# Building an expert router's list of rows by slot with one-hot products instead of indirect transfers

### Which function is being tuned?

```python
x = _layernorm(hidden_states, ln_gamma, ln_beta)
tokens = x.reshape(-1, D)
logits = tokens @ router_w                      # (8192, 8)
probs = jax.nn.softmax(logits, axis=-1)
topw, topi = jax.lax.top_k(probs, 2)
topw = topw / jnp.sum(topw, axis=-1, keepdims=True)
gates = jnp.zeros((T, 8)).at[jnp.arange(T)[:, None], topi].set(topw)
h = jax.nn.silu(jnp.einsum('td,edf->etf', tokens, w1))
y = jnp.einsum('etf,efd->etd', h, w2)
out = jnp.einsum('te,etd->td', gates, y)
return residual + out.reshape(Bz, Sz, D)
```

### Which lines change?

For every pair, VectorE splits its slot number into a place on 128 partitions (`places[:, n, 1]`) and one of 160 columns (`places[:, n, 0]`). For each of the 128 sets of 128 pairs it makes two tiles of unit rows: `of_row` (128 x 128), a one at the pair's partition, and `of_column` (128 x 160), the pair's result row plus one at its column. TensorE multiplies the two and adds up all 128 products in one PSUM tile, which then holds, by slot, the row plus one, or zero for an empty slot. Eight pairs of tiles are kept in turn. The DRAM list, its first filling, its indirect writes, its load and its turning are gone. `tokens` and `results` are derived from the sum at the end with eight operations instead of six, and the owner of each group is computed behind the unit rows instead of during the transfers.

```diff
-                sp.dma_start(slot_rows.rearrange("(p k) a -> p (k a)", p=P), empty_rows).then_inc(list_in, 16)
-                sp.wait_ge(scattered, 16 * 2 * TILES)
-                sp.dma_start(listed[:, :, :], slot_rows.rearrange("(c i p) a -> i c (p a)", c=2, p=P)).then_inc(list_in, 16)
...
-                pe.wait_ge(list_in, 32)
-                pe.wait_ge(slots_ready, 2)
-                for c in range(2):
-                    last = pe.transpose(ranks[:, P * c:P * c + NT // 2], listed[:, c, :], idn[0:NT // 2, 0:NT // 2])
-                last.then_inc(ranked, 1)
+                for i in range(2 * TILES):
+                    pe.wait_ge(marked, 2 * i + 2)
+                    pe.matmul(ranks[:, 0:NT], of_row[:, i % ONE_HOT, :], of_column[:, i % ONE_HOT, :],
+                              start=(i == 0), stop=(i == 2 * TILES - 1)).then_inc(listed, 1)
...
                 for n in range(2):
                     step(dve.tensor_tensor(equal[:, :, :], masks[n][:, :, :], place[:, :, :], ALU.mult))
                     step(dve.tensor_reduce(slots_f[:, :], equal[:, :, :], AX.X, ALU.add))
-                    dve.tensor_copy(slots[:, n, :], slots_f[:, :]).then_inc(slots_ready, 1)
-                    dve.wait_ge(slots_ready, n + 1)
+                    column = places[:, n, 0, :]
+                    step(dve.tensor_scalar(column, slots_f[:, :], 1.0 / P, -(P - 1) / (2.0 * P), ALU.mult, ALU.add))
+                    step(dve.tensor_scalar(column, column, TO_INTEGER, None, ALU.add))
+                    step(dve.tensor_scalar(column, column, -TO_INTEGER, None, ALU.add))
+                    step(dve.scalar_tensor_tensor(places[:, n, 1, :], column, float(-P), slots_f[:, :], ALU.mult, ALU.add))
+
+                for i in range(2 * TILES):
+                    n, t = i // TILES, i % TILES
+                    if i >= ONE_HOT:
+                        dve.wait_ge(listed, i - ONE_HOT + 1)
+                    dve.tensor_scalar(of_row[:, i % ONE_HOT, :], columns[:, 0:P], places[:, n, 1, t:t + 1], None, ALU.is_equal).then_inc(marked, 1)
+                    dve.tensor_scalar(of_column[:, i % ONE_HOT, :], columns, places[:, n, 0, t:t + 1], result_rows[:, i:i + 1],
+                                      ALU.is_equal, ALU.mult).then_inc(marked, 1)
...
-                dve.wait_ge(ranked, 2)
...
+                dve.wait_ge(listed, 2 * TILES)
+                step(dve.tensor_scalar(rows[:, :], ranks[:, 0:NT], -1.0, None, ALU.add))
+                chain(dve.tensor_scalar(filled[:, :], rows[:, :], 0.0, None, ALU.is_ge))
+                step(dve.tensor_scalar(second[:, :], rows[:, :], float(TOKENS), float(-TOKENS), ALU.is_ge, ALU.mult))
+                step(dve.tensor_tensor(second[:, :], rows[:, :], second[:, :], ALU.add))
+                chain(dve.tensor_tensor(tokens[:, :], second[:, :], filled[:, :], ALU.mult))
+
+                step(dve.tensor_tensor(rows[:, :], rows[:, :], empty_rows, ALU.subtract))
+                step(dve.tensor_tensor(rows[:, :], rows[:, :], filled[:, :], ALU.mult))
+                chain(dve.tensor_tensor(results[:, :], rows[:, :], empty_rows, ALU.add))
-
-            @block.gpsimd
-            def _(pool):
-                pool.wait_ge(list_in, 16)
-                pool.wait_ge(known_in, 16)
-                for n in range(2):
-                    pool.wait_ge(slots_ready, n + 1)
-                    for t in range(TILES):
-                        pool.indirect_dma_start(slot_rows[:, :], bass.IndirectOffsetOnAxis(ap=slots[:, n, t:t + 1].bitcast(U32), axis=0),
-                                                result_rows[:, n * TILES + t:n * TILES + t + 1], None).then_inc(scattered, 16)
```

More of the change, by code:

```diff
@@ L2422, in experts_stage @@
     y_rows = nc.dram_tensor("y_rows", (2 * TOKENS + SLOTS, D), F32).ap()
-    slot_rows = nc.dram_tensor("slot_rows", (SLOTS, 1), F32).ap()
     with ExitStack() as stage:
@@ L2446, in experts_stage @@
             turned_norm(nc, "moe_norm", H, idn, xT, twice=True, gamma_beta=gamma_beta, store_to=x_rows)
-            route(nc, xT, router, idn, const["routing"], gates, tokens, results, group_expert, slot_rows, E)
+            route(nc, xT, router, idn, const["routing"], gates, tokens, results, group_expert, E)
         slot_products(nc, idn, gamma_beta, w1, w2, hidden, tokens, results, group_expert, x_rows, y_rows)
@@ L2696, in _, with route @@
                 act.wait_ge(stored, 16 * GROUPS)
-def route(nc, xT, router, idn, routing, gates, tokens, results, group_expert, slot_rows, E):
+def route(nc, xT, router, idn, routing, gates, tokens, results, group_expert, E):
     NT = SLOTS // P
     MAXG = GROUPS
+    ONE_HOT = 8
+    TO_INTEGER = 1.5 * 2.0 ** 23
     with ExitStack() as part:
@@ L2726, in route @@
         slots_f = pt.sb("slots_f", [P, TILES])
[L2727 to L2731, removed]
+        places = pt.sb("places", [P, 2, 2, TILES])
+        of_row = pt.sb("of_row", [P, ONE_HOT, P])
+        of_column = pt.sb("of_column", [P, ONE_HOT, NT])
+        rows = pt.sb("rows", [P, NT])
+        second = pt.sb("second", [P, NT])
+        filled = pt.sb("filled", [P, NT])
         product = pt.ps("product", [E, 2, SEQ])
@@ L2739, in route @@
         views = []
-        for width in (2 * TILES, NT, E * MAXG, SLOT_GROUPS, TILES * E, P, P):
+        for width in (2 * TILES, NT, NT, E * MAXG, SLOT_GROUPS, TILES * E, P, P):
             views.append(known[:, at:at + width])
             at += width
-        result_rows, empty_rows, firsts, group_numbers, number, before, ones = views
+        result_rows, empty_rows, columns, firsts, group_numbers, number, before, ones = views
         number = number.rearrange("p (t e) -> p t e", e=E)
@@ L2748, in route @@
         own, exp_ready, exp_done = pt.sem("own"), pt.sem("exp_ready"), pt.sem("exp_done")
-        masks_ready, ranked, slots_ready, list_in = pt.sem("masks_ready"), pt.sem("ranked"), pt.sem("slots_ready"), pt.sem("list_in")
-        scattered = pt.sem("scattered")
+        masks_ready, ranked = pt.sem("masks_ready"), pt.sem("ranked")
+        marked, listed = pt.sem("marked"), pt.sem("listed")
         def wide(x):
@@ L2964, in constants @@
     routing = [
-        r[:, None] + P * np.arange(2 * TILES)[None, :],
-        2 * TOKENS + np.arange(SLOTS).reshape(P, SLOTS // P),
+        r[:, None] + P * np.arange(2 * TILES)[None, :] + 1,
+        2 * TOKENS + np.arange(SLOTS).reshape(SLOTS // P, P).T,
+        alike(np.arange(SLOTS // P)),
         alike(np.tile(np.arange(GROUPS) * GROUP_ROWS, 8)),
```

### What does the profiler show before the change?

How to read it: one execution, slowest core, us unless ns; L and a number is a source line. 1 busy time by engine, 2 the same in 40 slices (tenths; PEclk the granted TensorE clock), 3 DMA queues, 4 the chain that set the end, 5 groups by cost and what they waited for, 6 DMA issues and landing times. The chain is left out here.

```text
span 5107.4 us, 72143 instructions
## 1 busy us (share of the span) xinstructions
PE 4093.7 (80%) x20268; PEld 2049.9 (40%) x20268; DVE 2827.9 (55%) x4896; ACT 2135.7 (42%) x4456; POOL 1237.9 (24%) x1426
## 2 busy tenths in 40 slices
PE   4669999886699998949888797999994407999992
PEld 2323333332233333432666465444442104667662
DVE  3978888649788886461444231777778401111113
ACT  2536666525366665231666221566652101111110
POOL 6730000007300000020222000222222274444430
PEclk8879999998799999965999898999996658999996
DMA  6632222105422221000010101544440003433345
GB/s 82 182 114 77 79 77 76 41 1 171 122 79 75 79 78 42 0 7 2 9 40 25 34 0 28 100 84 84 84 84 31 24 0 86 105 108 98 103 103 162
DMA packets 412753, 354.93 MB, mean 69 GB/s; under 512 B 68157, under 2 KB 370192, under 8 KB 412624
## 3 DMA queue, kind: packets, MB, share of 16 engines
q1 hardware_dynamic: 381648, 309.24, 23.3%
q0 software_dynamic: 22528, 37.85, 3.6%
q10 hardware_dynamic: 8448, 6.29, 0.4%
HBM read 246.46 MB, written 105.55 MB: 69 GB/s over the span
## 5 line engine op out<-in xcount | busy, mean ns | idle before, releaser
L796 DVE TENSOR_REDUCE att_neg_max<-att_s_ps 128x1 f32<-128x512 f32 x1536 | 995.2, 685 | 198.5 <-PE att_s_ps L610 191.3
L738 ACT ACTIVATE att_probs<-att_st_ps 128x1024 f32<-128x1024 f32 x768 | 750.0, 1016 | 407.2 <-PE att_st_ps L673 407.1
L610 PE MATMUL att_s_ps<-main_H 96*128 96x512 bf16 x1536 | 557.5, 396 | 96.8 <-DVE att_neg_max L796 61.5
L673 PE MATMUL att_st_ps<-main_H 99*128 99x512 bf16 x1536 | 461.3, 383 | 14.2 <-DMA main_H<-att_max_rows 6.7
L2571 PE MATMUL slots_hid_ps<-slots_xT,slots_w 96*128 96x512 f32 x960 | 419.3, 593 | 0.0
L654 PE MATMUL att_o_ps<-att_probs,att_v_sb 128*32 128x512 f32 x3072 | 410.9, 607 | 1.4 <-ACT att_probs L738 1.4
L2608 ACT ACTIVATE slots_hid<-slots_hid_ps 128x512 f32<-128x512 f32 x240 | 143.3, 597 | 616.4 <-PE slots_hid_ps L2571 616.4
L610 PEld LDWEIGHTS att_s_ps<-main_H 96*128 96x128 bf16 x1536 | 132.9, 97 | 609.7 <-DVE att_neg_max L796 506.2
L2582 PE MATMUL slots_out_ps<-slots_w,slots_hid 128*128 128x192 f32 x1920 | 318.7, 326 | 1.3 <-DVE slots_y L2632 1.3
L771 POOL CAST att_max_parts<-att_neg_max 128x16 bf16<-128x16 f32 x96 | 18.8, 196 | 1217.4 <-DVE att_neg_max L796 1217.4
L2582 PEld LDWEIGHTS slots_out_ps<-slots_w,slots_hid 128*128 128x128 f32 x1920 | 311.1, 190 | 2.0 <-issue 2.0
(11 more groups left out here) (309 smaller groups left out, 7024.4 us busy)
## 6 DMA issues: line engine op xcount, KB each, us to landing
slots_w<-in_L_ffn_w_dram SPq DMA_DIRECT2D x80, 576.0 KB, 5.2
main_H<-q_parts SPq DMA_DIRECT2D x576, 64.0 KB, 2.2
main_H<-k_parts SPq DMA_DIRECT2D x576, 64.0 KB, 2.2
sets_v_rep<-v_rows SPq DMA_DIRECT2D x256, 128.0 KB, 4.6
v_rows<-proj_v_sb SPq DMA_DIRECT2D x96, 256.0 KB, 3.1
att_v_sb<-v_rows SPq DMA_DIRECT2D x96, 256.0 KB, 2.8
q_parts<-main_H SPq DMA_DIRECT2D x96, 192.0 KB, 2.3
k_parts<-main_H SPq DMA_DIRECT2D x96, 192.0 KB, 2.6
```

What stands on the lines that cost most here:

```text
L610: pe.matmul(s_ps[:, m % 2, :], q_sb[0:96, s, h, P * q:P * q + P], k_sb[0:96, s, h, :], start=True, stop=True).then_inc(s_done, 1)
L673: last = pe.matmul(st_ps[:, h, :], k_sb[0:ROWS, s, h, P * t:P * t + P], q_sb[0:ROWS, s, h, :], start=True, stop=True)
L738: act.activation(probs[:, t % 2, 2 * half:2 * half + 2, :], st_ps[:, 2 * half:2 * half + 2, :], ACT.Exp, scale=SCALE).then_inc(exp_done, 1)
L796: dve.tensor_reduce(neg_max[:, s % 2, h, q:q + 1], s_ps[:, m % 2, :], AX.X, ALU.max, negate=True).then_inc(s_read, 1)
```

### How long did it take before?

| what | value |
|---|---|
| time, median of 3 runs | 5107.8 us (5101.65 to 5117.0) |
| profiled execution: its own time | 5109.22 us |
| profiled execution: span of the trace | 5107.4 us |
| TensorE busy, share of the span | 4093.7 us, 80% |
| VectorE busy | 2827.9 us, 55% |
| ScalarE busy | 2135.7 us, 42% |
| GpSimd busy | 1237.9 us, 24% |

### Faster or slower?

Change in run time: -2.1%.

The kernel after the change takes 4998.66 us, the median of four runs (4994.14 to 5001.0), beside 5104.73 us before (5101.42 to 5117.0, four runs). The ratio is 0.9785, with a 95% interval of 0.9773 to 0.9796: faster by 106 us. The profiled execution's own time is 4999.47 us, its span 4997.7 us.

What follows compares the result with a forecast made beforehand. The prediction took VectorE's wait for the list as wholly on the path and VectorE as pacing the rounds replacing it: 5107.8 - 171.7 + 46 + 3 = 4985 us, 8 times in 10 between 4974 and 5020 us.

Steps and rivals of the forecast that it cites:

- The wait lies wholly on the path: VectorE's wait for the turned list, between owners and slot products: nothing else can start, so removing it saves 171.7 us.
- VectorE sets the pace of the rounds, TensorE keeps up: In the 128 rounds at the full clock, VectorE's 0.36 us a round exceeds TensorE's 0.28 us product, giving 46 us.
- A product is 0.28 us at the full clock: TensorE's one multiplication per round, 160 columns wide, was put at 0.28 us by column count at 2.4 GHz.
- The full clock for most of the rounds: TensorE was expected at 2.4 GHz for most rounds; at 1.2 GHz a product would be 0.55 us, the rounds 71 us.
- A round takes 0.36 us on VectorE: VectorE's two tiles per round: about 0.32 us, some 0.36 us with its wait, so 46 us for 128 rounds.
- 0.04 us for a wait: VectorE's wait in each round, counted in raising a round from about 0.32 us to some 0.36 us.
- Some 3 us for the other short operations: Short VectorE operations for the split of the slots and the longer end were to add some 3 us.

### Why was the prediction right, and which term was too small?

**The main cause.** VectorE had waited 171.7 us for a list that 128 indirect transfers wrote to DRAM, one every 1.26 us as a rule and 165.9 us from the first start to the last, and that was then read back. This wait is replaced by 128 rounds on chip, which VectorE paces at 0.469 us each, 60.0 us in all. From the first operation that places the slots to the start of the slot products, the kernel took 177.1 us before (4060.06 to 4237.16) and takes 67.2 us after (4060.49 to 4127.72): 109.9 us less. The two spans differ by 109.7 us. The measured time fell by 106 us, from 5104.73 to 4998.66 us. Of the lines below, the first three are from before, the last two from after; the second is a group with its first and last start, and the table load is the first instruction of the slot products.

```profile
4060.06 0.19 DVE L2887 CAST route_slots<-route_slots_f 128x64 int32<-128x64 f32 x1
L2911 POOL DMA_INDIRECT slot_rows<-route_known,route_slots x128: 954/958/1094, 4061.1 to 4227.0; - x128
4237.16 1.28 ACT L2478 ACT_TABLE_LOAD   x1 [202.46 <-PEq L2755]
```

```profile
4060.49 0.20 DVE L2885 TENSOR_SCALAR route_places<-route_slots_f 128x64 f32<-128x64 f32 x1
4127.72 1.28 ACT L2477 ACT_TABLE_LOAD   x1 [92.59 <-PEq L2757]
```

**The wait lies wholly on the path: right.** The slot products gather by the finished list, so all of the wait was to be saved. With the rounds left out and a known list in place, the kernel took 4944.68 us beside 5112.52 us for the kernel before, a ratio of 0.9673 (0.9657 to 0.9689), 168 us less. What follows the list starts earlier and lasts as long: 870.2 us before, 870.0 us after the change.

**VectorE sets the pace of the rounds, TensorE keeps up: right.** In the changed kernel TensorE's weight loads waited for VectorE 116 times and VectorE for no product. With VectorE making only the first eight pairs of unit rows, the 128 products took 36.9 us, not 60.

**A product is 0.28 us at the full clock: right.** It was taken by the column count from products of 192 columns; alone, a product took 0.269 us.

**The full clock for most of the rounds: right.** The granted clock was 0.50, the level of 1.2 GHz, from the first product at 4064.44 to 4068, after a stretch of 15.4 us in which TensorE had 0.74 us of work. It was 1.00 from 4070 to the end of the rounds. The slow start cost the rounds nothing, as VectorE waited for no product. The Trainium skill, in "TensorE: Matmul & The Clock Gate" (Part 1: The HAM clock gate), says that the throttled clock is the default and that activity releases it. The trace agrees, with 0.50 at first and 1.00 later.

**A round takes 0.36 us on VectorE: too small; this is the step that failed.** It measured 0.469 us, so 128 rounds took 60 us where 46 us were counted. The sum forecast a saving of 122.7 us and the spans show 109.7 us: 13 us less, of which the rounds are 14 us, and 1 us came back from the short operations. The times, 4985 us forecast and 4999 us measured, are 14 us apart; the median of the kernel before, on which the sum stands, moved in its turn from 5107.8 to 5104.73 us with a fourth run.

The 0.36 us were twice the 0.16 us between the starts of two operations of 160 columns, and 0.04 us for a wait. The 0.16 us came from operations with constants. Those of a round read per-partition scalars, one for the row tile and two for the column tile. With constants in their place, and the same comparison and widths, they took 0.227 and 0.244 us in place of 0.286 and 0.363 us, the rounds 37.3 us, and the kernel 4978.36 us (ratio 0.9739, 0.9723 to 0.9755). Each per-partition scalar thus costs some 0.06 us, and the three of a round 0.18 us, from a round of 0.29 us with constants to 0.469 us.

That the miss was not 23 us (128 x 0.18) is luck: the 0.04 us for a wait that VectorE never had, and the 0.03 us by which two operations were priced above 0.29 us, stood against it.

Nor do such scalars cost VectorE its rate: with 160 more columns in the column tile a round grew by 0.084 us, 0.52 ns a column. In the changed kernel's trace `tensor_tensor` on 512 columns took 0.69 us, 0.19 us more than on 320 (0.50 us), 1.0 ns a column. The Trainium skill, in "VectorE: DVE Perf Modes" (The perf-mode tier table), gives fp32 `tensor_scalar` between SBUF tiles twice the rate of `tensor_tensor`. These traces agree, with 0.52 against 1.0 ns a column.

The trace of the kernel before held the right price in another line. Its norm has `tensor_scalar` operations with two per-partition scalars (to subtract and to multiply) on 192 columns; here are four of them in the timeline, and their group:

```profile
3986.15 1.23 DVE L1017 TENSOR_SCALAR moe_norm_rows<-moe_norm_once,moe_norm_mean_var,moe_norm_rstd 128x192 f32<-128x192 f32 x4
L1017 DVE TENSOR_SCALAR moe_norm_rows<-moe_norm_once,moe_norm_mean_var,moe_norm_rstd 128x192 f32<-128x192 f32 x64 | 19.9, 374 | 1.2 <-POOL moe_norm_rstd L1055 1.1
```

Four of them span 1.23 us, and one of them is 0.374 us long in the mean of its group, so they start (1.23 - 0.374) / 3 = 0.285 us apart. Less 32 columns at the 0.52 ns measured later, that is 0.27 us for the column tile, which is what the changed kernel shows (4064.03 to 4064.30). With 0.20 us for the row tile, which only the changed kernel shows (4063.83 to 4064.03), the rounds come to 60 us.

**Some 3 us for the other short operations: right in kind, too large.** This term stood for the split of the slots and the longer end. Beside the wait and the rounds, the stretch from the first placing operation to the slot products was 177.1 - 171.7 = 5.4 us before and 67.2 - 60.0 = 7.2 us after, 1.8 us more.

### What carries over to other kernels?

A short operation that is repeated is to be priced from a row with the same kinds of operands, not only the same name and width: in tiles of 128 and 160 columns, three per-partition scalars were 0.18 of the 0.469 us of a round. A chain of small indirect transfers that one engine issues in order, here 128 at 1.26 us each, can be worth replacing by dense work on idle engines, when nothing else can run meanwhile. An engine that counts as busy all the time need not be the bound; who waits for whom, or the work run alone, decides.

### What did the runs show of the hardware that was not expected?

A per-partition scalar operand of VectorE's `tensor_scalar` on fp32 tiles costs some 0.06 us: 128 columns took 0.227 us with a constant and 0.286 us with one such scalar, 160 columns 0.244 us with two constants and 0.363 us with two such scalars. The cost did not grow when the 160 columns were made 320. Also, TensorE's full clock did not outlast the gather that follows the rounds: it was granted 1.00 until 4124.5, had 0.22 us of work in the next 15.5 us, and was granted 0.50 when the slot products began, so the rounds did not warm it up for them.
